# Two graph-attention blocks in one launch: the last batch of block 2 laid out anew, and the first preparation of block 2 spread over block 1's last two batches

**Profile.** The page is one execution under the profiler, slowest core; times in us unless marked ns, Lnnn a source line. Parts: engine busy times, 40 slices in busy tenths (PEclk is TensorE's granted clock), DMA queues, the critical chain, the costliest instruction groups (busy, mean ns, idle before and its releaser), DMA issues.

```text
span 1243.4 us, 25633 instructions
## 1 busy us (share of the span) xinstructions
PE 1137.4 (91%) x10166; PEld 754.3 (61%) x10166; DVE 813.4 (65%) x1709; ACT 789.8 (64%) x1436; POOL 535.7 (43%) x835
## 2 busy tenths in 40 slices
PE   5699999999997689999999999999999999997685
PEld 3355665566665366576676576677667667654454
DVE  4876777677674347766756765675685676675374
ACT  3355554555441377867877877887795796877462
POOL 3433333333441124255555556547437627534401
PEclk9799999999999699999999999999999999999797
DMA  7001011101100200201200300400400210120100
GB/s 211 1 18 35 1 35 34 35 1 36 34 18 1 76 2 19 60 2 35 77 2 20 93 1 2 111 2 2 111 2 2 77 36 2 45 68 1 34 1 17
DMA packets 64213, 42.26 MB, mean 34 GB/s; under 512 B 2272, under 2 KB 61024, under 8 KB 64096
## 3 DMA queue, kind: packets, MB, share of 16 engines
q1 hardware_dynamic: 64096, 40.64, 11.7%
HBM read 21.76 MB, written 12.58 MB: 28 GB/s over the span
## 4 chain that ended last, share of the span: by engine, by line
PE 49%; ACT 9%; POOL 3%; DVE 3%; issue 1%; DMA 1%; SPq 0%; ACTq 0%; DVEq 0%; POOLq 0%
PE banks L1944 14%; PE banks L1933 9%; PE banks L1960 8%; PE banks L444 6%; ACT prob L1595 4%; PE banks L436 2%; PE banks L472 2%; PE banks L1917 2%; DVE prob L1744 1%; PE banks L429 1%; ACT pt L1605 1%; PE banks L1909 1%; ACT pt L1616 1%; PE banks L1901 1%; POOL post L293 1%
## 5 line engine op out<-in xcount | busy, mean ns | idle before, releaser
L1744 DVE CUSTOM_DVE_ANT_0 prob<-banks,off 128x1024 f32<-128x1024 f32 x256 | 306.8, 1219 | 134.0 <-PE banks L1933 133.6
L1595 ACT ACTIVATE prob<-prob,ntop 128x1024 f32<-128x1024 f32 x256 | 295.4, 1154 | 19.4 <-DVE ntop L1744 18.5
L1944 PEld LDWEIGHTS banks<-ident,prob 128*128 128x128 f32 x2048 | 227.6, 142 | 118.8 <-issue 63.0
L1944 PE MATMUL banks<-ident,prob 128*128 128x128 f32 x2048 | 276.2, 278 | 16.3 <-ACT pt L1605 13.3
L1933 PE MATMUL banks<-qk 32*128 32x512 f32 x512 | 147.7, 653 | 11.5 <-DMA kswap<-qk 6.4
L1933 PE MATMUL banks<-kswap,qswap 32*128 32x512 f32 x512 | 147.7, 653 | 0.0
L1605 ACT ACTIVATE pt<-banks 128x512 f32<-128x512 f32 x148 | 88.4, 597 | 92.9 <-PE banks L1944 92.4
L757 POOL TENSOR_SCALAR z<-z 128x1024 bf16<-128x1024 bf16 x64 | 67.1, 1048 | 153.2 <-DVE z L941 152.9
L1139 PE MATMUL banks<-hT 128*128 128x512 f32 x256 | 126.3, 617 | 5.2 <-ACT prob L832 3.7
L1616 ACT ACTIVATE pt<-banks 128x512 f32<-128x512 f32 x192 | 115.2, 600 | 24.6 <-PE banks L1944 24.6
L832 ACT ACTIVATE prob<-banks,nmax 128x1024 f32<-128x1024 f32 x64 | 71.2, 1113 | 90.0 <-DVE nmax L953 89.6
(11 more groups left out here) (201 smaller groups left out, 1772.9 us busy)
## 6 DMA issues: line engine op xcount, KB each, us to landing
xin<-in_x SPq DMA_DIRECT2D x8, 512.0 KB, 5.1
pt<-in_adj SPq DMA_DIRECT2D x8, 512.0 KB, 10.3
after_block<-xn SPq DMA_DIRECT2D x8, 512.0 KB, 3.5
h1x<-after_block SPq DMA_DIRECT2D x8, 512.0 KB, 4.5
x_of_two_batches<-h1x SPq DMA_DIRECT2D x8, 512.0 KB, 3.2
qswap<-qk SPq DMA_DIRECT2D x16, 256.0 KB, 3.8
hid<-x_of_two_batches SPq DMA_DIRECT2D x7, 512.0 KB, 5.4
hid<-after_block SPq DMA_DIRECT2D x7, 512.0 KB, 4.0
```

What stands on the lines that cost most here:

```text
L1595: nc.scalar.activation(prob[:, u % SLOTS, :], prob[:, u % SLOTS, :], ACT.Exp, bias=ntop[:, u:u + 1], scale=-1.0, accum_out=den[:, par, u:u ...
L1744: nc.vector.tensor_tensor_reduce(prob[:, u % SLOTS, :], scores[u % 2], off[:, u // H, :], 1.0, 3.0e38, ALU.add, ALU.min, ntop[:, u:u + 1]) ...
L1944: ins = nc.tensor.transpose(banks[:, BANK_T + half, P * q:P * (q + 1)], prob[:, u % SLOTS, P * t:P * (t + 1)], ident[:, :])
```

**Starting point.**

| what | value |
|---|---|
| time, median of 3 | 1243.63 us |
| time of the profiled execution | 1245.2 us |
| its span in the profile | 1243.4 us |
| mean granted TensorE clock | 0.97 |
| PE busy | 1137.4 us (91%) |
| DVE busy | 813.4 us (65%) |
| ACT busy | 789.8 us (64%) |
| POOL busy | 535.7 us (43%) |

**Task.**

```python
h = relu(layernorm(x))                       # x: 8 x 1024 x 128
x = x + L0(h, adj)                           # block 1
h = relu(layernorm(x))
out = x + L1(h, adj, adj)                    # block 2

def L0(inputs, graph, W, b_lin, b):
    h = inputs @ W + b_lin
    scores = (h @ h^T) * graph               # 1024 x 1024 per batch
    scores = where(scores == 0, -1e16, scores)
    return softmax(scores) @ h + b

def L1(x, L, adjacency, Wc, bc, g1, be1, Wq, Wk, Wv, Wo, bo, g2, be2, W1, b1, W2, b2, g3, be3):
    L_norm = 2 * L / (eigvalsh(L)[-1] + 1e-8) - I
    h = relu(layernorm((L_norm @ x) @ Wc + bc, g1, be1))
    x1 = h + x
    q, k, v = x1 @ Wq, x1 @ Wk, x1 @ Wv      # 4 heads of 32
    scores = where(adjacency > 0, q @ k^T / sqrt(32), -1e9)
    o = softmax(scores) @ v                  # per head
    x2 = layernorm(x1 + o @ Wo + bo, g2, be2)
    m = gelu(x2 @ W1 + b1) @ W2 + b2         # hidden width 256
    return layernorm(x2 + m, g3, be3)
```

**Change tried.** AUX1_PRE is a new table for the last but one batch of block 1, AUX1_LAST and TAIL1 (the tables of its last batch and of the list behind it) are new: the norm, h1t and g of block 2's first batch start one batch earlier, the graph convolution and the norm behind it stand in the units of the last batch, and the tail has single steps (T transposes, E exp, L and H evacuations, c and d quarters of the values) in place of "attn0" and "attn1". The swapped copies of the first batch's q and k go from the tail into the two halves of hid, where the scores of batch 0 read them; the store of the last batch of block 1 has a place of its own (xn7). In block 2 the last batch has a new table, own lists of who evacuates which half (LO_LAST, HI_LAST, PAIRED_LAST), and its closing steps stand in that table and in one list for each engine (TAIL_PE, TAIL_ACT, TAIL_DVE, TAIL_POOL), with other PSUM banks; the semaphores of the closing norms are split in two. The second half of the file's changes is bookkeeping for that: which semaphore frees a bank for the next step.

```diff
-AUX1_LAST = {0: ([], ["pw0", "ln1_stats0"]), 1: (["ln1_stats1", "ln1_norm"], ["pw1"]), 2: (["ot0"], ["norm", "ln1_relu0"]),
-             3: (["ln1_relu1"], ["last"]), 4: (["h1t0"], ["h1t1", "nd"]), 5: (["g0"], ["g1", "gsplit"]),
-             6: (["ot1"], ["gmid"]), 7: ([], ["ag0a", "ag0b"])}
-TAIL1 = ["attn0", "ag0c", "ag0", "ag1a", "ag1b", "ag1c", "ag1", "attn1", "lng_stats0", "lng_stats1", "fo0", "lng_apply0", "lng_apply1", "fo1",
-         "lng_relu", "x1t0", "x1t1", "q0", "q1", "qstack", "v0", "v1", "k0", "k1", "kstack"]
-SEAM_BANK = {"x1t1": 0, "q1": 0, "k1": 0, "v1": 0}
+AUX1_PRE = {
+    0: ([], ["ln1_stats0", "ln1_stats1", "ln1_norm"]), 1: (["pw0", "ln1_relu0"], ["ln1_relu1"]), 2: ([], ["h1t0"]),
+    3: (["ot0"], ["pw1", "h1t1"]), 4: (["h0T0"], ["h0T1"]), 5: (["hT0"], ["hT1"]), 6: (["g0"], ["norm"]),
+    7: (["ot1"], ["hrow0", "hrow1"]),
+}
+AUX1_LAST = {
+    0: (["pw0"], []), 1: (["g1", "pw1"], ["gsplit", "norm"]), 2: (["ot0"], []), 3: (["last", "gmid"], ["nd"]),
+    4: (["ag0a", "ag0b"], ["ag0c", "ag0"]), 5: (["lng_stats0"], ["ag1a", "ag1b", "ag1c"]),
+    6: (["ag1"], ["lng_stats1", "ot1"]), 7: (["lng_apply0"], ["lng_apply1"]),
+}
+TAIL1 = ["E7", "H6", "L6", "T6", "lng_relu", "c2", "c3", "T7", "O0", "L7", "fo0", "x1t0", "x1t1", "q0", "off", "H7",
+         "q1", "k0", "k1", "d0", "d1", "d2", "d3", "O1", "v0", "fo1", "v1"]
+SEAM_BANK = {"x1t0": 0, "x1t1": 3, "k0": 2, "k1": 3, "q0": 0, "q1": 7, "v0": 1, "v1": 3}
...
 BESIDE_LAST = {
-    4: (["rt0"], ["rt1"]), 6: ([], ["wo0"]), 7: (["wo1"], []),
-    13: (["x2t0"], ["x2t1"]), 14: ([], ["w10", "w11", "w12", "w13"]), 17: (["w20"], ["w21"]),
+    6: (["rt0"], []), 7: (["rt1"], []), 9: (["wo0", "wo1"], []), 15: ([], ["x2t0"]),
+    16: (["x2t1", "w10", "w11", "w12", "w13"], ["w20"]), 18: (["w21", "f_rd0"], []), 22: ([], ["f_wo0"]),
+    28: (["f_x2t0"], ["f_rd1"]), 29: ([], ["f_wo1", "f_w1a0"]), 31: (["f_w1b0"], []),
 }
 ASIDE_LAST = {
-    2: ([], ["x1b"]), 3: (["rden"], []), 4: (["rt0"], ["rt1"]), 6: ([], ["wo0"]), 7: (["wo1"], []),
-    9: (["ln2_stats0"], ["ln2_stats1"]), 10: (["ln2_norm"], []), 13: (["x2t0"], ["x2t1"]),
-    14: ([], ["w10", "w11", "w12", "w13"]), 17: (["w20"], ["w21"]), 18: ([], ["ln3_stats0"]),
-    19: ([], ["ln3_stats1"]), 20: (["ln3_norm"], []),
+    4: ([], ["rden"]), 5: ([], ["x1b"]), 6: ([], ["rt0"]), 7: ([], ["rt1"]),
+    9: (["wo0", "wo1", "ln2_stats0", "ln2_stats1"], ["f_bo0", "ln2_norm"]), 15: ([], ["x2t0"]),
+    16: (["x2t1", "w10", "w11", "w12", "w13"], []), 17: (["w20"], []), 18: ([], ["f_rd0", "w21", "ln3_stats0"]),
+    19: (["ln3_stats1"], ["ln3_norm"]), 21: ([], ["f_on0"]), 24: ([], ["f_wo0"]), 25: (["f_ln2_0"], []),
+    26: ([], ["f_ap2_0"]), 28: (["f_x2t0"], ["f_rd1"]), 29: (["f_on1"], ["f_wo1", "f_w1a0", "f_ln2_1"]),
+    31: (["f_w1b0"], []),
 }
...
+LO_LAST = (0, 1, 2, 4, 5, 6, 7, 8, 9, 11, 13, 14, 15, 16, 17, 18, 20, 21, 22, 23, 24, 25, 26, 28, 30)
+HI_LAST = (0, 3, 9, 13, 15, 17, 19, 21, 25, 29)
+PAIRED_LAST = (0, 2, 4, 5, 13)
...
-FINAL_AT = {7: ["bo0"], 20: ["rd0"], 21: ["on0"], 22: ["wo0"], 23: ["ln2_0"], 25: ["ap2_0"], 26: ["x2t0"], 27: ["w1a0"],
-            28: ["w1b0"], 29: ["rd1", "on1"], 30: ["wo1"], 31: ["ln2_1"]}
-FINAL_BANK = {"rd0": 7, "wo0": 7, "x2t0": 7, "w1a0": 7, "w1b0": 7, "w20": 3, "rd1": 7, "wo1": 7, "x2t1": 1, "w11": 7,
-              "w21": 1, "rd2": 0, "wo2": 2, "x2t2": 0, "w12": 2, "w22": 7}
+FINAL_BANK = {"rd0": 7, "wo0": 7, "x2t0": 7, "w1a0": 7, "w1b0": 7, "w20": 7, "rd1": 7, "wo1": 7, "x2t1": 1, "w11": 1,
+              "w21": 4, "rd2": 3, "wo2": 2, "x2t2": 5, "w12": 1, "w22": 3}
+TAIL_PE = ("T30", "f_x2t1", "f_rd2", "T31", "f_w11", "V1", "f_wo2", "f_w20", "f_w21", "f_x2t2", "f_w12", "f_w22")
+TAIL_ACT = ("E31", "L30", "L31", "H30", "f_x2t1", "H31", "f_rd2", "f_w11", "f_gelu0", "f_x2t2", "f_w12")
+TAIL_DVE = ("f_ap2_1", "f_rd2", "L30", "L31", "f_on2", "H30", "f_wo2", "f_ln2_2", "f_w20", "f_ap2_2", "f_ln3_0",
+            "f_w21", "f_ap3_0", "f_w22", "H31", "f_ln3_1", "f_ln3_2", "f_ap3_1", "f_ap3_2")
+TAIL_POOL = ("f_rd2", "f_ap2_1", "f_ln2_2", "f_ln3_0", "f_ap2_2", "f_ln3_1", "f_ln3_2")
...
                 nc.scalar.wait_ge(*filled(s, n))
+                if n == 1:
+                    nc.scalar.wait_ge(x1_out, 16 * (B + 1))
                 nc.scalar.activation(vrow[:, par, tiles, :], bank.rearrange("p (t d) -> p t d", t=HT), ACT.Copy)\
                     .then_inc(done, 1)
...
             if bk == B - 1:
                 steps = [s for u in range(T) for half in AUX1_LAST[u] for s in half] + TAIL1
                 return AUX1_LAST, [s for s in steps if s in ("pw0", "pw1", "norm", "last", "nd", "ot0", "ot1", "fo0", "fo1")]
+            if bk == B - 2:
+                return AUX1_PRE, [s for u in range(T) for half in AUX1_PRE[u] for s in half if s not in PREP2]
...
+        xn7 = vrow[:, 1, :, :]
+        qswap0, kswap0 = hid[:, 0, :], hid[:, 1, 0:HALF]
...
             for bt in range(1, B - 1):
                 load(bt, bt % 2)
-                body(bt, bt % 2, None)
-
-            sp.wait_ge(x1_out, 16 * (B - 1))
-            sp.dma_start(h1x[:, :, :], one(x1_dram, 0)).then_inc(x_in2, 16)
+                if bt == B - 2:
+                    sp.wait_ge(x1_out, 32)
+                    sp.dma_start(h1x[:, :, :], one(x1_dram, 0)).then_inc(x_in2, 16)
+                body(bt, bt % 2, bt if bt >= B - 2 else None)
             body(B - 1, (B - 1) % 2, B - 1)
+
+            sp.wait_ge(x1_done, 1)
+            sp.dma_start(rows(kept_dram[0]), h1x[:, :, :]).then_inc(x1_kept, 16)
+            for src, dst, s in ((qk[:, 1, 0, HALF:N], kswap0, "k1"), (qk[:, 0, 0, :], qswap0, "q1")):
+                sp.wait_ge(*P2.freed(s, 0))
+                for k in (0, 2 * HD):
+                    sp.dma_start(dst[k:k + 2 * HD, :], src[2 * HD - k:4 * HD - k, :]).then_inc(swap_in, 16)
 
             _, order = lists(B - 1)
             sp.wait_ge(aux_free, base(B - 1) + order.index("fo1") + 1)
-            sp.dma_start(rows(x1_dram[B - 1]), xn[:, :, :]).then_inc(x1_out, 16)
-
-            sp.wait_ge(x1_done, 1)
-            sp.dma_start(rows(kept_dram[0]), h1x[:, :, :]).then_inc(x1_kept, 16)
-            sp.wait_ge(x1_kept, 16)
-            sp.wait_ge(x1_out, 16 * (B + 1))
+            sp.wait_ge(x1_out, 16 * B)
+            sp.dma_start(rows(x1_dram[B - 1]), xn7).then_inc(x1_out, 16)
 
         @block.gpsimd
         def _(pool):
@@ -742,14 +765,14 @@
                 if bk == 0:
...
             _, order = lists(B - 1)
             for s in TAIL1:
-                if s == "attn0":
+                if s == "E7":
                     exp_unit(B * T - 1, T - 1, (B - 1) % 2)
-                    evac_hi(B - 1, T - 2)
-                if s == "attn1":
-
+                if s in ("H6", "H7"):
+                    evac_hi(B - 1, int(s[1]))
+                if s == "O0":
                     copy_out(2 * B - 2, 0, base(B - 1) + order.index("ot1") + 1)
-                    evac_hi(B - 1, T - 1)
+                if s == "O1":
                     copy_out(2 * B - 1, 1, None)
...
+                        if s in ("ag0", "ag1"):
+                            dve.wait_ge(lam_done, 1)
+                        if s in PREP2:
 
...
-                    evac_lo(B - 1, T - 2)
-                if s == "attn1":
-                    evac_lo(B - 1, T - 1)
-
+                if s in ("L6", "L7"):
+                    evac_lo(B - 1, int(s[1]))
+                if s == "off":
                     for j in range(T):
                         nc.vector.tensor_scalar(off[:, j, :], off[:, j, :], FAR, None, ALU.mult).then_inc(off_ready, 1)
                 if s in ("fo0", "fo1"):
                     output(s, value, B - 1, (B - 1) % 2)
-                if s in ("ag0", "ag1"):
-                    dve.wait_ge(lam_done, 1)
                 if s in PREP2:
                     P2.dve_step(s, 0, seam_bank(s))
             dve.wait_ge(off_ready, 2 * T)
@@ -1079,11 +1101,11 @@
                 return nc.tensor.transpose(banks[:, j, :].bitcast(BF16)[:, P * i:P * (i + 1)],
                                            off[:, i, P * j:P * (j + 1)], identb[:, :])
...
             for s in TAIL1:
-                if s == "attn0":
-                    transpose_unit(B * T - 2, T - 2)
-                    for c in (2, 3):
-                        values_chunk(2 * B - 2, 0, (B - 1) % 2, c)
-                if s == "attn1":
-                    transpose_unit(B * T - 1, T - 1)
-                    for c in range(4):
-                        values_chunk(2 * B - 1, 1, (B - 1) % 2, c)
+                if s in ("T6", "T7"):
+                    transpose_unit((B - 1) * T + int(s[1]), int(s[1]))
+                if s[0] == "c":
+                    values_chunk(2 * B - 2, 0, (B - 1) % 2, int(s[1]))
+                if s in ("d0", "d1", "d2", "d3"):
+                    values_chunk(2 * B - 1, 1, (B - 1) % 2, int(s[1]))
                 if s in ("fo0", "fo1"):
-                    output(int(s[-1]), seam[s], B - 1)
```

(130 more changed lines are left out.)

207 lines of the change are left out of this document (90 added, 117 removed).

**Effect.** Change in run time: -3.0%.

The changed kernel took 1205.41 us (median of 4, 1203.73 to 1206.03) beside 1243.04 us (1242.17 to 1244.23) of the kernel before on the same chips: a ratio of 0.9695, with a 95% interval of 0.9678 to 0.9711. It is 37.6 us faster. The profiled execution took 1205.89 us, with a span of 1204.1 us and a mean granted clock of 0.987 (before 0.970).

A forecast was written before the change was run, and what follows sets the result against it. The prediction held that TensorE is not kept fed at three places: the seam, block 2's last batch and the end. Gains of 13 + 11 + 6 = 30 us lead from 1243.6 to 1213.5 us, range 1200 to 1229.

The forecast's parts named there:

- The last batch: Last batch of block 2: PE's waits of 4.67 and 10.94 us for POOL and the slow restart shrink, worth 11 us.
- the discount: Last batch of block 2: up to 18 us of gain taken as 11, since the batch soon meets DVE and ACT limits.
- the restart: Last batch of block 2: PE starts again at the low clock after its waits; counted within the up to 18 us.
- The seam: Between blocks 1 and 2: 12.5 us of PE waits and some 4 us of low-clock work go, less 3.5 us: 13 us.
- The new waits: Last batch of block 1, where DVE, POOL and the eigenvalue chain get denser: 3.5 us charged against the seam's gain.
- the half-clock one: Seam: some 4 of the 19 us of PE work in that slice, done at the low clock, counted as removed.
- The end: Closing steps: w11 ahead of the values and ap2_2 ahead of ln3_0 remove some 6 us.
- The forecast's way to a slower kernel: Norm work delays block 1's last softmaxes and the new split overloads ACT in the last batch: about 1248 us; slower 0.03.

**Why the prediction held as a whole and where its terms missed.**

The prediction said 1213.5 us (1200 to 1229), 30 us less than before, made of 13 us at the seam between the blocks, 11 us in the last batch of block 2 and 6 us at the end. (1243.6 less 30 is 1213.6; the 0.1 changes nothing.) The kernel took 1205.4 us, 37.6 us less: direction and range held. The terms did not hold alike, and it is in part luck that the sum did, as one was too large by 7 us and another too small by 14.

**The main cause.** Most of the gain is two waits of PE (TensorE) for POOL in the last batch of block 2, and the slow clock behind them. With all of block 2's last batch and its closing lists put back as before, the kernel took 1237.7 us, so block 2's part of the change is 32.3 of the 37.6 us. With that old layout and one step moved, the reciprocals and POOL's 0.61 us copy of them set ahead of the 11.9 us of norm on POOL, it took 1225.7 us: 12.0 us for one step's place. With PE's requests for the other norm (x2t and what follows) moved about two units later as well it took 1216.4 us, another 9.4 us. The two moves together give 21.4 us. The Trainium skill, "PSUM — Partial Sum Buffer", section "Engine vs sequencer instructions", calls the queues of ScalarE, VectorE and GpSimd strictly first in, first out. By that rule a short step pays for all that stands ahead of it, and the trace agrees: before the change the copy began at 1177.24, 0.06 us ahead of the end that the profile gives the last norm step, though its reciprocals had been written by 1167.1.

**The last batch, foreseen at 11 us, measured 25.0 us: the term that was far too small.** The waits of 4.67 and 10.94 us for POOL and the slow restart were read rightly, but not how the change would end them: the prediction had PE ask for both later, and for rd0, the transposes of the reciprocals, PE asks two units earlier than before; only POOL's place for the copy ended that wait. Three sizes were wrong. First the discount: the prediction summed the waits and the restart to up to 18 us and cut that to 11, because the batch would meet the limits of DVE and ACT soon after. It did not. In an 85 us window of the changed batch DVE is busy 61.4 us, ACT 68.6 and PE 79.1, at a granted clock of 1.00: PE is the busiest, as in the batches ahead of it. The busy times before the change gave no ground for such a discount either: in the same work DVE had 62.4 and ACT 65.6 us in 108. Second the restart, at 2.4 of the 18 us: from the first to the last softmax of the batch the two moves took 20.3 us, 15.1 of idle PE and 5.2 of work that went faster at the full clock. Third the rest of the new layout, which was not counted: the changed kernel is 5.2 us shorter there than the kernel with the two moves alone. Of this the split of the evacuations is the larger part, as the changed kernel with the old split took 3.4 us longer in this stretch (1.6 us in the whole kernel, 1207.0 us). So ACT and DVE did limit the batch a little, at a few us and not at 7.

**The seam, foreseen at 13 us, measured 5.7 us: over-estimated.** The changed seam with the old block 2 took 1237.7 us beside 1243.4 us (4 to 8 us by the interval; the two profiled kernels differ by 7.3 us up to the end of block 2's first batch). Of the waits that the prediction named, PE's 6.17 us for the layer norm of h1x is gone, and so is its 6.36 us for the swapped keys; ahead of the same scores PE now waits 1.26 us, by the profile for its own sequencer. That is 11.3 us less. That the value matmuls hide the copies is shown: with them ahead of the projections the kernel took 1211.1 us, 5.7 us more, and PE waited 6.83 us for the keys. From the start of batch 6 of block 1 to the first scores of block 2 the two kernels differ by 8.8 us, and there the terms can be compared. The new waits were set at 3.5 us, and that was right: PE's idle time fell by 7.9 us (from 16.4 to 8.6) and not by 11.3, so 3.4 us came elsewhere. Nearly all of it, 3.1 us, is in batch 6 (2.1 of it a wait for ACT's evacuation, behind ACT's part of the moved norm, which had itself waited 5.3 us for POOL's); batch 7 has 0.7 us as before. The term that missed is the half-clock one, set at 4 us: PE's busy time fell only from 120.0 to 119.1 us. The tail runs at the full clock now, but behind the wait in batch 6 PE ran at a granted clock of 0.62 for 4.5 us, by an estimate from that mean 3.4 us of them at the low level, in a batch that was free of it. The other 1.3 us are the wait that is left ahead of the first scores. Between these 8.8 us and the 5.7 of the medians 3 us stay open. Batch 0 of block 2 took 91.3 us where it was 89.5, but of the five other kernels with the same seam two took 89.5 and three 90.9 to 91.2, so this 1.8 us is not put down to the change.

**The end, foreseen at some 6 us, measured 6.9 us: the size held, part of the cause was not foreseen.** The prediction had ap2_2, the last apply of the second norm, wait behind w20 and its norm, and w20 for a late gelu. With just these two orders undone the changed kernel took 1210.55 us, 5.1 us more. About 1.85 us of that is the clock, which the prediction did not count here: the last two products of the hidden layer, w12 and w22, take 2.04 us each in that kernel, at a granted clock of 0.50, and 1.10 and 1.13 us in the changed kernel, at 1.00. The Trainium skill, "TensorE: Matmul & The Clock Gate", section "Terms", puts the penalty of a throttled stretch at about its time x (1 - K/N), K of every N pulses being passed; that is half of the time at a granted clock of 0.50. These rows come near it, at 0.94 and 0.91 us of 2.04.

The Trainium skill, "DMA: Bandwidth & Descriptors", section "Rules for kernel authors", advises to issue a DMA early, compute, and wait for it late. At the seam the trace agrees: with the value matmuls behind the sending PE did not wait for the copies, and with no PE work left to put over them it waited 6.83 us, though they were sent in the tail as well.

**The other side.** The forecast's way to a slower kernel (denser norm work stalls the softmax of block 1's last batches, and the new split overloads ACT, 1248 us) happened in its first half, at 3.1 us of waits in batch 6, and not in its second: the new split made the last batch 3.4 us shorter.

What is left open: of the 11.0 us between the kernel at 1216.4 us and the changed one, the closing orders are 5.1 and the split 1.6 when each is undone alone. By their traces the two differ by 5.2 us in the last batch, where the split is 3.4, and by 6.2 us behind its last softmax, where the closing orders are 5.8. The remaining 2 to 4 us, the places of rt, wo, rd1 and the first closing piece, were not taken apart.

**What to carry to other kernels.**

Where PE waits for a small step of another engine, look at what that engine does in the time of the wait: if it is work that nobody needs yet, moving the short step ahead of it can be worth the whole wait and the slow clock behind it (12.0 us here for 0.61 us of work on POOL). Before a gain is discounted for "the next limit", work that limit out from the busy times of that stretch; here they left room for nearly all of the gain. When steps move into a stretch where PE was never idle, count the waits that they make there and the low clock behind them: at the seam 3.4 of the 11.3 us of waits removed came back in this way, and PE's busy time fell by 0.9 us only.

**What the hardware did that was not expected.**

The clock made small orders of work at the end larger than their waits: with w11 behind the last values and the last apply behind a norm, PE idled 3.37 and 2.67 us, and then ran w12 and w22 in 2.04 us each, at a granted clock of 0.50; with gaps of 0.54 and 1.15 us at the same places they took 1.10 and 1.13 us. The 24 matmuls between the two long gaps took 2.92 us in both kernels, at 1.00, so the fall of the clock shows only behind the second gap. In the last batch a wait of 10.95 us was followed by eight transposes in 1.91 us, at a granted clock of 0.50, without the wait by the same eight in 1.04.
